# Masks carried in the spare 64 rows of the score matmuls, and value matmuls two chunks behind

**Profile.** One profiled execution on the slowest core, in us unless ns is written; L12 is line 12 of the kernel. 1 busy time (PEld: TensorE's weight loads), 2 busy tenths in 40 slices (PEclk: granted clock), 3 DMA queues, 4 the chain that ended last, 5 costly groups with the idle time before them and its releaser, 6 DMA issues. The chain is left out here.

```text
span 1442.7 us, 30500 instructions
## 1 busy us (share of the span) xinstructions
PE 1249.8 (87%) x9674; PEld 969.7 (67%) x9707; DVE 884.0 (61%) x2462; ACT 596.3 (41%) x1174; POOL 215.6 (15%) x221
## 2 busy tenths in 40 slices
PE   4599999898989899887359999999999999999910
PEld 2244555555545455544259999999999999999910
DVE  5445465757666665755555675767575757566536
ACT  2366656464655656443032322323232323232227
POOL 2000000020203030112301111111111111111105
PEclk9799999999999999999569999999999999999965
DMA  2554546555354555552761302221212131131045
GB/s 80 136 127 118 132 117 147 132 147 155 109 147 118 126 136 135 151 158 74 213 182 31 118 30 73 72 88 57 95 51 95 51 101 45 37 109 41 27 170 188
DMA packets 95418, 155.69 MB, mean 108 GB/s; under 512 B 9440, under 2 KB 68320, under 8 KB 91232
## 3 DMA queue, kind: packets, MB, share of 16 engines
q1 hardware_dynamic: 84576, 132.48, 33.4%
q0 software_dynamic: 6528, 17.90, 3.6%
q10 hardware_dynamic: 4224, 4.19, 0.9%
HBM read 99.93 MB, written 54.62 MB: 107 GB/s over the span
## 5 line engine op out<-in xcount | busy, mean ns | idle before, releaser
L1252 PE MATMUL HB<-hx,hi 128*128 128x256 f32 x1152 | 328.2, 285 | 2.9 <-DVE lx L1368 2.9
L1252 PE MATMUL HB<-lx,hi 128*128 128x256 f32 x1152 | 324.6, 282 | 0.0
L1252 PE MATMUL HB<-hx,lo 128*128 128x256 f32 x1152 | 323.6, 281 | 0.0
L738 ACT ACTIVATE probs<-SC 128x768 f32<-128x768 f32 (+1 forms) x320 | 257.3, 829 | 144.6 <-PE SC L597 143.4
L1337 ACT ACTIVATE gate_s<-HB 128x256 f32<-128x256 f32 x288 | 107.9, 382 | 364.7 <-PE HB L1252 360.3
L593 PE MATMUL SC<-QS,KS 128*128 128x384 f32 (+1 forms) x576 | 211.6, 446 | 17.6 <-DMA QS<-q_stack 11.7
L1398 DVE TENSOR_TENSOR prod<-gate_s,HB 128x256 f32<-128x256 f32 x288 | 120.9, 420 | 166.2 <-ACT gate_s L1337 125.7
L1252 PEld LDWEIGHTS HB<-hx,hi 128*128 128x128 f32 x1152 | 218.7, 190 | 3.3 <-DVE lo L1354 3.3
L1252 PEld LDWEIGHTS HB<-hx,lo 128*128 128x128 f32 x1152 | 218.8, 190 | 0.0
L1252 PEld LDWEIGHTS HB<-lx,hi 128*128 128x128 f32 x1152 | 218.2, 189 | 0.0
L616 PE MATMUL OP<-probs,VA 128*32 128x192 f32 (+4 forms) x2048 | 162.7, 390 | 37.6 <-ACT probs L738 32.6
(11 more groups left out here) (158 smaller groups left out, 1578.1 us busy)
## 6 DMA issues: line engine op xcount, KB each, us to landing
QS<-q_stack SPq DMA_DIRECT2D x64, 512.0 KB, 9.9
raw_w<-in_w SPq DMA_DIRECT2D x96, 256.0 KB, 3.2
q_stack<-hl_q SPq DMA_DIRECT2D x64, 256.0 KB
xg<-xs SPq DMA_DIRECT2D x38, 258.0 KB, 2.7
k_stack<-hl_k SPq DMA_DIRECT2D x32, 256.0 KB
KS<-k_stack SPq DMA_DIRECT2D x32, 256.0 KB, 7.5
got<-ys SPq DMA_DIRECT2D x8, 1024.0 KB, 7.4
Xin<-in_x SPq DMA_DIRECT2D x8, 512.0 KB, 12.4
```

The costliest lines, as they stand in the source:

```text
L738: nc.scalar.activation(spread(probs[:, c % 4, 0:1], [[512, nb], [1, cols]]), spread(SC[c % 2][:, 0:1], [[512, nb], [1, cols]]), ACT.Exp, s ...
L1252: last = mm(out, w[:, a, c], x[:, s, a, :], start=(a == 0 and p == 0), stop=(a == DH - 1 and p == 2))
```

**Timings so far.**

- median of 3 runs: 1439.1 us (1436.34 to 1439.3)
- the profiled execution: 1444.5 us, span 1442.7 us
- busy, us and share of the span: TensorE matmul 1249.8 (87%), weight load 969.7 (67%), VectorE 884.0 (61%), ScalarE 596.3 (41%), GpSimd 215.6 (15%)
- HBM: read 99.93 MB, written 54.62 MB

**Task.**

```python
def sdpa(q, k, v, mask):
    scores = jnp.einsum('bhqd,bhkd->bhqk', q, k) / np.sqrt(HD)
    scores = jnp.where(mask, scores, -1e30)
    return jnp.einsum('bhqk,bhkd->bhqd', jax.nn.softmax(scores, axis=-1), v)
# global: mask = i >= j.   local: mask = (i >= j) & (i - j < 64)
x = layernorm(x0)
x = x + global_latent_attn(rmsnorm(x, norm1_w), ...)
x = x + local_gqa_attn(rmsnorm(x, norm2_w), ...)
x1 = x0 + layernorm(x)
f = layernorm(x1)      # top 2 of 8 experts, softmax of their two logits
out = x1 + layernorm(sum over the 2 experts of w_e * ((silu(f @ w1[e]) * (f @ w3[e])) @ w2[e]))
```

**Patch.**

- The mask matmuls are gone. The 64 idle rows of the stacks hold an identity that repeats every 64 queries (in the queries) and a row of mask per query place (in the keys), so that one matmul over 128 rows gives a masked score. Keys are kept in up to four versions, by which mask stands beside them.
- A score chunk is now two banks, each of one tile of 128 keys by 128 queries for four heads at once. Tiles off the diagonal (global layer) use the 64 rows alone; diagonal and window tiles are made of matmuls of 64 queries by four heads, 256 columns. A group has 5 chunks (global) or 3 (local), so an item has 20 or 12 steps.
- Value matmuls stand LAG = 2 chunks behind their exponentials' chunk.
- There is one set of queries and keys in place of two, loaded group by group, each after the item before has been scored in that group.
- The items' order begins with four global ones and ends with four local ones. Other work has new places in the steps, and the first expert's weights share memory with the queries.

```diff
-for _name, _n in (("ident", P), ("before", P), ("ones", P), ("mask0", P), ("mask1", P + WIN),
+for _name, _n in (("ident", P), ("before", P), ("ones", P), ("maskB0", P), ("maskA", P), ("maskB1", P), ("maskC", P),
...
-CHUNKS = [[(0, 0, 2, 1), (0, 2, 2, 1), (1, 0, 2, 1), (1, 2, 2, 1), (2, 0, 4, 2), (3, 0, 4, 4)],
-          [(0, 0, 4, 2), (1, 0, 4, 2), (2, 0, 4, 2), (3, 0, 4, 4)]]
...
-ITEMS = ([(0, b) for b in range(3)] + [(1, 0)] + [(l, b - 2 * l) for b in range(3, B) for l in range(2)]
-         + [(1, B - 2), (1, B - 1)])
+ITEMS = ([(0, b) for b in range(4)] + [x for b in range(4, B) for x in ((1, b - 4), (0, b))]
+         + [(1, b) for b in range(B - 4, B)])
...
-HRING, VRING, NPR = 5, 3, 3
...
+HRING, VRING, NPR, LAG = 6, 3, 3, 2
+PW, HALFP = 1408, 704
+
+
+CPG = (5, 3)
+LAST = ((1, 3, 4, 4), (1, 1, 2, 2))
+BANKS0 = [(kt, j) for kt in range(TT) for j in range(kt, TT)]
+AT0 = (0, 512, 896, 1152)
+CHUNK0 = [sum(KVH * CPG[l] for l, _ in ITEMS[:k]) for k in range(NK + 1)]
+
+
+def steps(k):
+    return KVH * CPG[ITEMS[max(k, 0)][0] if k < NK else 1]
+
+
+def after(k, s, kts):
+
+
+    out = []
+    for i in (k - 1, k):
+        if 0 <= i < NK:
+            l, past = ITEMS[i][0], s + (steps(i) if i < k else 0)
+            out += [(i, g, kt) for g in range(KVH) for kt in kts if CPG[l] * g + LAST[l][kt] + LAG == past]
+    return out
...
+PLACES = {20: dict(norm=(0, 1, 2, 3), parts=(2, 3, 4), split=(3, 4, 5), out=(6, 7), turn=8, turned=9,
+                   project=(10, 12, 14, 16), rope=(11, 13, 15, 17), qk=(18, 19)),
+          12: dict(norm=(0, 1, 2, 3), turn=1, turned=2, parts=(2, 3, 4), split=(3, 4, 5), out=(5, 6),
+                   project=(6, 7, 8, 9), rope=(7, 8, 9, 10), qk=(11, 11))}
...
-        QS = [sb(f"QS{n}", [P, 2, HPG * S], F32R) for n in range(2)]
-        KS = [sb(f"KS{n}", [P, KVH, S], F32R) for n in range(2)]
+        QS = A["QS"]
+        KS = sb("KS", [P, KVH, 4, S], F32R)
         VA = [sb(f"VA{n}", [P, TT, KVH, 2 * HD]) for n in range(VRING)]
-        probs = sb("probs", [P, 4, 1024])
+        probs = sb("probs", [P, HPG, PW])
...
-                if k >= 2:
-                    sp.wait_ge(exped, CHUNK0[k - 1])
-                sp.wait_ge(unstacked[2], UNSTACK[2] * (k + 1))
-                for n in two:
-                    ks = k_stack[r][n]
-                    sp.dma_start(KS[r][64 * n:64 * (n + 1), n::2, :].bitcast(F32),
-                                 bass.AP(ks.tensor, ks.offset, [[S, 4 * HD], [2 * 4 * HD * S, 2], [1, S]])
-                                 ).then_inc(k_stacked[r][n], 16)
-                for g in range(KVH):
-                    if g % 2 == 0:
-                        sp.wait_ge(unstacked[g // 2], UNSTACK[g // 2] * (k + 1))
-                    row = 64 * (g % 2)
-                    q = q_stack[r][g // 2, 0, 0, HPG * (g % 2)]
-                    sp.dma_start(QS[r][row:row + 64, g // 2, :].bitcast(F32),
-                                 bass.AP(q.tensor, q.offset, [[2 * HPG * S, 2 * HD], [0, 2], [1, HPG * S]])
-                                 ).then_inc(q_stacked[r][g], 16)
+                        else:
+                            sp.dma_start(k_stack[r][:, part].rearrange("g d k s -> g d (k s)"),
+                                         hl_k[:, :, :].rearrange("p k s -> p (k s)").bitcast(F32)
+                                         ).then_inc(unstacked[n], 16)
+
+            def load_stacks(k, g):
+
+
+                l, r, row = ITEMS[k][0], k % 2, 64 * (g % 2)
+                if k > 0:
+                    sp.wait_ge(scored, CHUNK0[k - 1] + CPG[ITEMS[k - 1][0]] * (g + 1))
+                sp.wait_ge(unstacked[2], 32 * (k + 1))
+                ks, n = k_stack[r][g], 2 + l
+                sp.dma_start(KS[row:row + 64, g, l:l + n, :].bitcast(F32),
+                             bass.AP(ks.tensor, ks.offset, [[S, 4 * HD], [0, n], [1, S]])).then_inc(k_stacked[g], 16)
+                sp.wait_ge(unstacked[g // 2], 32 * (k + 1))
+                q = q_stack[r][g // 2, 0, 0, HPG * (g % 2)]
+                sp.dma_start(QS[row:row + 64, g, :].bitcast(F32),
+                             bass.AP(q.tensor, q.offset, [[2 * HPG * S, 2 * HD], [0, 2], [1, HPG * S]])
+                             ).then_inc(q_stacked[g], 16)
...
+                    if 0 <= k < NK - 1:
+                        for g in range(KVH - 1):
+                            if s == max(CPG[ITEMS[k][0]] * (g + 1) + 1, at["split"][2]):
+                                load_stacks(k + 1, g)
...
+            for g in range(KVH):
+                row, at = 64 - 64 * (g % 2), CONST["maskB0"][0]
+                pool.wait_ge(pads_set, 3)
+                pool.wait_ge(setup_g, VRING + g)
+                nc.gpsimd.tensor_copy(KS[row:row + 64, g, :, :].rearrange("p v (t k) -> p v t k", t=TT),
+                                      spread(const[row:row + 64, at:at + 1], [[P, 4], [0, TT], [1, P]])
+                                      ).then_inc(setup_g, 1)
...
-            def score_unit(k, u):
-                l, r = ITEMS[k][0], k % 2
-                g, kt = divmod(u, TT)
+            def block_of(k, g, out, at, stride, kt, off, version):
+
+
+                q = QS[:, g, kt * P + off:kt * P + off + 1]
+                return mm(spread(out[:, at:at + 1], [[stride, HPG], [1, 64]]), KS[:, g, version, kt * P:(kt + 1) * P],
+                          spread(q, [[S, HPG], [1, 64]]), start=True, stop=True)
+
+            def full_tile(k, g, out, kt, j):
+
+
+                row = 64 * (g % 2)
+                q = QS[row:row + 64, g, j * P:j * P + 1]
+                return mm(out, KS[row:row + 64, g, 1, kt * P:(kt + 1) * P], spread(q, [[S, HPG], [1, P]]),
+                          start=True, stop=True, tile_position=(row, 0))
+
+            def score_chunk(k, i):
+                l, c = ITEMS[k][0], CHUNK0[k] + i
+                g, i = divmod(i, CPG[l])
+                if i == 0:
+                    if k == 0:
+                        pe.wait_ge(setup_a, g + 1)
+                        pe.wait_ge(setup_g, VRING + g + 1)
+                    pe.wait_ge(k_stacked[g], 16 * (k + 1))
+                    pe.wait_ge(q_stacked[g], 16 * (k + 1))
+                if c >= 2:
+                    pe.wait_ge(exped, c - 1)
+                bank = [SC[c % 2][:, 512 * n:512 * (n + 1)] for n in two]
+                if l == 0:
+                    for n in two:
+                        kt, j = BANKS0[2 * i + n]
+                        if j > kt:
+                            last = full_tile(k, g, bank[n], kt, j)
+                        else:
+                            block_of(k, g, bank[n], 0, P, kt, 0, 1)
+                            last = block_of(k, g, bank[n], 64, P, kt, 64, 0)
+                elif i == 0:
+                    block_of(k, g, bank[0], 0, P, 0, 0, 1)
+                    block_of(k, g, bank[0], 64, P, 0, 64, 2)
+                    block_of(k, g, bank[1], 64, P, 1, 0, 1)
+                    last = block_of(k, g, bank[1], 0, P, 1, 64, 2)
+                elif i == 1:
+                    block_of(k, g, bank[0], 0, P, 0, 128, 3)
+                    block_of(k, g, bank[0], 64, P, 1, 128, 3)
+                    block_of(k, g, bank[1], 0, P, 2, 0, 1)
+                    last = block_of(k, g, bank[1], 64, P, 2, 64, 2)
+                else:
+                    block_of(k, g, bank[0], 0, P, 3, 0, 1)
+                    block_of(k, g, bank[0], 64, P, 3, 64, 2)
+                    last = block_of(k, g, bank[1], 0, 64, 2, 128, 3)
+                last.then_inc(scored, 1)
+
+            def weights(k, g, kt, h):
+
+                if ITEMS[k][0] == 0:
+                    return probs[:, h, AT0[kt]:AT0[kt] + width(0, kt)]
+                at = HALFP * (g % 2) + (0, 320, 384, 576)[kt]
+                if kt == 1:
+                    return spread(probs[:, h, at:at + 1], [[-64, 3], [1, 64]])
+                return probs[:, h, at:at + width(1, kt)]
+
+            def pv_unit(k, g, kt):
+                l = ITEMS[k][0]
                 w = width(l, kt)
-                mw = CONST[f"mask{l}"][1] if l == 1 and w > P else P
-                if kt == 0:
-                    if g == 0:
-                        for n in two:
-                            pe.wait_ge(k_stacked[r][n], 16 * (k // 2 + 1))
-                    if g % 2 == 0:
-                        for n in two:
-                            pe.wait_ge(q_stacked[r][g + n], 16 * (k // 2 + 1))
-                for n, (_, h0, nh, per) in chunks_of(l, u):
-                    c = CHUNK0[k] + n
-                    if c >= 2:
-                        pe.wait_ge(exped, c - 1)
-                    sc = SC[c % 2]
-                    for j in range(0, nh, per):
-                        out = spread(sc[:, 512 * (j // per):512 * (j // per) + 1], [[w, per], [1, w]])
-                        q = QS[r][:, g // 2, (h0 + j) * S + kt * P:(h0 + j) * S + kt * P + 1]
-                        mm(out, KS[r][:, g, kt * P:(kt + 1) * P], spread(q, [[S, per], [1, w]]),
```

(234 more changed lines are left out.)

174 lines of the change are left out of this document (51 added, 123 removed).

**After the run.** Slower: a run takes 1.5% more time than it did.

The changed kernel takes 1460.5 us (median of 4 runs, 1460.0 to 1461.2) against 1438.1 us before: 1.0147 times as long, 95% interval 1.0128 to 1.0166. It is slower by 22 us, where 1370 was forecast. (The profiled executions took 1460.0 and 1444.5 us, so the two traces differ by a few us less than the medians.)

What follows compares the result with a forecast made beforehand. The prediction took TensorE to bound the middle of attention and summed 1439 - 75 (masks) + 11 (more score matmuls) - 15 (two chunks behind) + 10 (new waits) = 1370 us, range 1335 to 1408.

Steps and rivals of the forecast that it cites:

- The masks are 75 us: Attention on TensorE: removing 576 mask matmuls, 155,600 columns at 0.47 ns a column, was to save 75 us.
- Score columns stay the same, 224 more matmuls cost 11 us: Attention scores: same columns in 800 matmuls and weight loads instead of 576, 224 more at 0.05 us, adding 11 us.
- Two chunks behind give back 15 us: Value matmuls in attention: running two chunks behind was to recover some 15 of 32.6 us waiting for exponentials.
- New waits of 10 us for stacks or DVE's chain, most in the last four items: Local items, mostly the last four: larger key loads into one buffer set were to add 10 us of waits.
- The way to the other side: Split, store and load back outlast short items; TensorE waits some 6 us in each of 16, about 1456 us; slower 0.08.

**Why the prediction was wrong.**

**The main cause.** The kernel got slower because the new off-diagonal score matmuls use a tile of 64 rows between matmuls over 128. With those matmuls over all 128 rows, against keys whose mask rows are zero (and half as many keys again to load for a global item), it took 1419.4 us instead of 1460.5, 0.987 of the kernel before instead of 1.0147. Each change of tile size leaves the weight load uncovered. At full clock a 512-column score matmul held TensorE for a mean of 385 ns over 64 rows and 328 ns over 128 (0.42 against 0.24 us at the widest contrast), the scores of a global item for 16.3 against 13.4 us, and the item took 38.6 against 35.4 us. The kernel before needed 39.4 us with its masks.

**The clock came with it.** Behind a gap of 2 to 3.5 us in TensorE's work the granted clock fell to the lower level (1.2 GHz) in every kernel here. The gap stands inside a local item in the kernel before and at the start of a global item after the change. Before the change the clock was back after 3.4 us. With the 64-row tiles it stayed down for 10 to 21 us in the global items (up to 24 us in the version with two buffers), although TensorE was busy 47.5 of 48.1 us in the first of them (mean clock 0.79). With 128 rows it was back after 3.4 to 7 us (0.96, item 36.5 us). Over the five such stretches of the alternating part that is 61, 20 and 17 us at half clock (64 rows, 128 rows, before). As an estimate, half of the 41 us that the 128 rows took away, about 20 us, is what the clock gave back of the 41 us of time. The 3.2 us that each of eight global items gained at full clock make another 25, so the two account for all of it. Leaving the masks out of the kernel before did not prolong the half clock (3.4 us each time), so less work for TensorE alone isn't the reason. Whether it is the half-filled array or the weight loads in the open was not separated.

**"The masks are 75 us": mis-sized by about two.** With the mask matmuls taken out of the kernel before, the experts started 35 us earlier (702.3 against 737.6 us) and one run was 30 us shorter. The forecast took 73 us from a price per column. The slots that the masks held were even more, 5.4 us of a 39.4 us global item and some 94 us over all. What was wrong is that a removed slot becomes time. Of the 5.4 us, 1.3 went back to the score matmuls and 0.9 to new idle time, so that 3.1 were gained. The value matmuls' waits for the exponentials rose from 19.4 to 35.4 us over some 500 us. The local items lost 51 us of slots and became 10 us shorter. With router work TensorE had been busy only 35.7 of 40.6 us in them, and DVE 30.7, so TensorE alone did not bound them.

**"Score columns stay the same, 224 more matmuls cost 11 us": the step that failed.** It priced by number and columns and put the tile size at nothing, though the diff shows it (tile_position on the 64-row form). The score slots rose by 3.8 us in each of 8 global items, and the projection behind them by 0.7 (5.1 against 4.4 us): 36 us in place of 11 before the clock is counted. The price for the number alone was fair. With all matmuls over 128 rows the score slots are 0.9 us above those before in a global item and about 0.4 in a local one, some 10 us in all.

**"Two chunks behind give back 15 us": right.** On the 128-row version one chunk instead of two cost 1.06% (15 us), with 37.2 us of waits for exponentials again and 1.4 us with two. The size is partly luck: the forecast took about half of the waits that stood in the kernel before, and without the masks there were more of them. Without this term the change would have been slower still.

**"New waits of 10 us for stacks or DVE's chain, most in the last four items": right in place, too small.** In the four short local items at the end DVE waited for buffers of the router's work that were still being loaded or scattered. With two buffers for the residual and the router's rows the kernel took 1442.3 instead of 1460.5 us, and 18 us is the price of that alone. Late stacks came (8.1 us of TensorE's waits from 526 us on), but the larger wait was DVE's for the residual load (10.3 us) and the scatters (9.5 us), and TensorE's for DVE behind it (21.8 us).

**The sum, by what runs showed.** 1438 - 35 (masks) - 15 (two chunks) + 41 (tile size, with its clock) + 18 (buffers at the end) is 1447, and 1460.5 was measured. The terms are not independent, since taking the masks away made waits that the second chunk hides. Some 13 us are left. The candidates are the part from the last exponential to the experts (68.7 against 56.4 us, and still 64.2 with two buffers), the first item's 6 us more and the remaining late stacks. In the first of these the router picks experts for two sequences and not for one, presumably because of the new order of the items. No run changed that order alone, nor the single set of queries and keys. With the score matmuls over 128 rows and two buffers together the kernel took 0.9681 of before (1394.6 us). That is the direction of the forecast. It is still 25 us above the forecast's 1370: the masks gave 40 us less than it counted, and the part behind the last exponential stayed 9.5 us longer than before (65.9 us).

**The way to the other side** was named as stacks that come too late in every item. It wasn't that. It gave each of 16 items 6 us, and between 80 and 580 us the kernel waited 2.5 us for stacks in all.

**What to carry to other kernels.**

Price a matmul by the distance from its start to the next start, with its neighbours, and not by its busy row or its columns. When a diff changes the tile of some matmuls (rows or columns of the array) between others of full size, look at where their weight loads start, and try the full array with zeros in the unused rows as well as the smaller tile. Work that is taken off the bounding engine is worth no more than the gap to the next bound, here ScalarE's exponentials and in other items other waits. When cheap items come one behind the other, ask whether the buffers of their side work (loads, scatters, router steps) come free fast enough, and how much of that work is left behind the last item.

**What the runs showed of the hardware.**

- At a change of tile the weight load started only with its own matmul, when the matmul before was through. A 512-column matmul held TensorE 0.42 us over 64 rows between full-size ones and 0.24 us in a run over 128 (means of a global item 385 and 328 ns).
- After a gap of 2 to 3.5 us the granted clock was at its lower level for 3.4 to 7 us with full-size score matmuls and for 10 to 21 us in global items with 64-row ones, with TensorE busy in both.
- A 512-column score matmul held TensorE 264 ns with a mask matmul behind it and 375 ns with value matmuls (tile 128*32) behind it, so taking out a short matmul gave back less than its slot.
